# Side work of an attention kernel moved between engines and steps, and a last image laid out column by column

## The edit

Six things. The first mixing term of the wide bands and of the coarse bands, and the copies of the coarse weights, go from VectorE to ScalarE. The remaining mixing terms of the coarse bands are done one a step instead of three; those of the third fine band move from steps 12 to 14 to steps 17 and 18. VectorE scales the heads after the side work of a step instead of before. At the end ScalarE's last exponentials and TensorE's last transposes move ahead. The fine rows' result is kept in another order in DRAM: four stores of 16 KB instead of one of 64 KB, and one load instead of two. The residuals are added to the bands before the columns are combined, not to the combined columns; the combined image keeps the 32 channels of a column together, and TensorE reads the weights of a channel with a stride of 32 elements. The pieces of 8 channels now have three operations, and two trend additions stand between them instead of one.

```diff
-BAND_MIX_STEPS = {1: 1, 2: 12}
+BAND_MIX_STEPS = {1: 1, 2: 16}
-RESIDUAL_STEP = last_unit(pair_of(True, HALF, 0, 3)) + 7
-COLUMN_STEP = STEPS - 1
+COARSE_MIX_STEPS = {10: (0, 1), 11: (0, 2), 12: (1, 1), 13: (1, 2), 14: (2, 1), 15: (2, 2)}
-COARSE_WEIGHT_STEPS = {8: 0, 9: 1, 10: 2, 11: 3}
+COARSE_WEIGHT_STEPS = {5: 0, 6: 1, 7: 2, 8: 3}
-        fine_out = dram("fine_out", [BANDS, 4, 4, PART, CH])
+        fine_out = dram("fine_out", [BANDS, 4, 16, LINES, CH])
-        columns = lohi.rearrange("p (c j dj) -> p dj j c", c=CH, dj=2)
+        columns = lohi.rearrange("p (j dj c) -> p dj j c", c=CH, dj=2)
...
-                    sp.dma_start(fine_out[band][j].rearrange("r p c -> p r c"), lines(ring[:, 0:PART])).then_inc(done, 16)
+                    for part in range(4):
+                        dst = fine_out[band][j][CHUNK * part:CHUNK * (part + 1)].rearrange("s q c -> q s c")
+                        sp.dma_start(dst, lines(ring[QUARTER * part:QUARTER * (part + 1), 0:PART])).then_inc(done, 16)
...
-                for part in range(2):
-                    row = HALF * n + QUARTER * part + 8 * j
-                    src = fine_out[band][j].rearrange("s (part cp q) c -> part cp s (q c)", part=2, cp=2)[part]
-                    sp.dma_start(att_fine[row:row + 8, m], src).then_inc(s_fload[band], 16)
+                row = HALF * n + 16 * j
+                sp.dma_start(att_fine[row:row + 16, m], fine_out[band][j].rearrange("s q c -> s (q c)")).then_inc(s_fload[band], 16)
...
-            def add_attention():
-                nc.vector.scalar_tensor_tensor(out=half_rows(res_fine, 0)[:, 1], in0=half_rows(att_fine, 0)[:, 1], scalar=GAIN_FINE,
-                                               in1=half_rows(high, 0)[:, 0], op0=ALU.mult, op1=ALU.add).then_inc(s_fres, 1)
-            def neighbouring_columns(dj):
-                nc.vector.tensor_tensor(columns[:, dj], lines(res_fine[:, 0]), lines(res_fine[:, 1]),
-                                        (ALU.add, ALU.subtract)[dj]).then_inc(s_cols, 1)
-            def add_to_columns(m, dj, chans):
-                sign = -1.0 if m and dj else 1.0
-                to = half_rows(columns, 1)[:, dj, :, chans]
-                return nc.vector.scalar_tensor_tensor(out=to, in0=lines(half_rows(att_fine, 1)[:, m])[:, :, chans], scalar=sign * GAIN_FINE,
-                                                      in1=to, op0=ALU.mult, op1=ALU.add)
+            def add_attention(band, chans=slice(0, CH)):
+                n, m = places[band]
+                of = lambda a: lines(half_rows(a, n)[:, m])[:, :, chans]
+                given = of(res_fine) if n else lines(half_rows(high, 0)[:, band])[:, :, chans]
+                return nc.vector.scalar_tensor_tensor(out=of(res_fine), in0=of(att_fine), scalar=GAIN_FINE, in1=given, op0=ALU.mult, op1=ALU.add)
+            def last_columns(k):
+                chans = slice(CH // PIECES * k, CH // PIECES * (k + 1))
+                add_attention(2, chans).then_inc(s_last, 1)
+                dve.wait_ge(s_last, k + 1)
+                for dj, op in enumerate((ALU.add, ALU.subtract)):
+                    last = nc.vector.tensor_tensor(columns[:, dj, :, chans], lines(res_fine[:, 0])[:, :, chans], lines(res_fine[:, 1])[:, :, chans], op)
+                last.then_inc(s_lohi, 1)
...
-            for n in range(-4, STEPS + 3):
+            for n in range(-4, STEPS):
                 unit_step(n)
-            def last_attention(k):
-                for dj in range(2):
-                    last = add_to_columns(1, dj, slice(CH // PIECES * k, CH // PIECES * (k + 1)))
-                last.then_inc(s_lohi, 1)
+            dve.wait_ge(s_fload[0], 16 * 4)
+            add_attention(0).then_inc(s_fres, 1)
+            scale_heads(STEPS - 3)
+            dve.wait_ge(s_fload[1], 16 * 4)
+            dve.wait_ge(s_highmove, 32)
+            add_attention(1).then_inc(s_fres, 1)
+            scale_heads(STEPS - 2)
+            scale_heads(STEPS - 1)
...
             for k in range(PIECES):
-                last_attention(k)
-                if k == 1:
-                    add_trend(GROUPS - 1)
+                last_columns(k)
+                if k < 2:
+                    add_trend(GROUPS - 2 + k)
...
+            def first_terms(bands, mixed, level, g):
+                share = mix[:, level, BANDS * g:BANDS * g + 1]
+                return nc.scalar.activation(mixed, bands, ACT.Identity, scale=share)
+                if n == STEPS - 1:
+                    exponentials(n)
                 if segment_of(n - 2):
                     copy_attended(n - 2)
-                if segment_of(n):
+                if segment_of(n) and n < STEPS - 1:
                     exponentials(n)
+                if n in COARSE_WEIGHT_STEPS:
+                    coarse_weights(COARSE_WEIGHT_STEPS[n])
+                for g, step in BAND_MIX_STEPS.items():
+                    if n == step:
+                        first_terms(high[:, 0], mixed_fine[:, g], 0, g).then_inc(s_bandmix0, 1)
+                if n == COARSE_STEP + 3:
+                    copy(mixed_coarse[:, 0], bands_coarse[:, 0], 0.25).then_inc(s_cmixed, 1)
+                    for g in range(BANDS):
+                        first_terms(bands_coarse[:, 1], mixed_coarse[:, 1 + g], 1, g).then_inc(s_cmix0, 1)
...
-            outputs(STEPS - 3, 0)
-            outputs(STEPS - 3, 1)
             pe.wait_ge(s_sub, 2 * STEPS)
             mode_dft_product(HEAD_GROUPS)
             transposed_weights(STEPS - 1)
+            outputs(STEPS - 3, 0)
+            outputs(STEPS - 3, 1)
...
-                        last = mm(half_rows(bank, u)[:, SIZE * i:SIZE * (i + 1)], lohi[:, OWN * ch:OWN * (ch + 1)], spectral[:, ch],
+                        last = mm(half_rows(bank, u)[:, SIZE * i:SIZE * (i + 1)], lohi.rearrange("p (j c) -> p c j", c=CH)[:, ch], spectral[:, ch],
                                   start=True, stop=True)
```

More of the change, by code:

```diff
@@ L117, in stores_of @@
     seg = place_of(pair)[0]
-    return 1 if seg.rows else 2 * seg.parts
+    return (4 if seg.fine else 1) if seg.rows else 2 * seg.parts
 def loaded(pair):
@@ L332, in half_image @@
         s_cbands = sem("s_cbands")
+        s_bandmix0 = sem("s_bandmix0")
         s_cmix0 = sem("s_cmix0")
@@ L397, in half_image @@
         s_fres = sem("s_fres")
-        s_added = sem("s_added")
-        s_cols = sem("s_cols")
+        s_last = sem("s_last")
         s_lohi = sem("s_lohi")
@@ L484, in load_pair @@
                     if seg.length == HALF:
-                        src = fine[band].rearrange("i (wh j l) c -> wh j i (l c)", wh=2, j=4)[part][j]
+                        src = fine[band].rearrange("i (j part l) c -> part j i (l c)", part=2, j=4)[part][j]
                     else:
@@ L699, in mix_fine @@
             def mix_fine(k, g, cols, d):
-                if d:
+                if d == 1 and k >= PIECES:
+                    dve.wait_ge(s_bandmix0, g)
+                elif d:
                     dve.wait_ge((s_mix0, s_mix1)[d - 1], k + 1)
@@ L808, in center_weights @@
                                                scalar=-1.0 / CH, in1=src, op0=ALU.mult, op1=ALU.add).then_inc(s_wcenter, 1)
[L810 to L816, removed]
             def coarse_work(step):
@@ L826, in coarse_work, with coarse_mix @@
                     split_columns(coarse_sum[:, :], bands[0:2])
+                elif step == 2:
                     dve.wait_ge(s_cdiff, 1)
                     split_columns(coarse_diff[:, :], bands[2:4]).then_inc(s_cbands, 1)
[L829 to L837, removed]
+            def coarse_mix(g, d):
+                dve.wait_ge((s_cmix0, s_cmix1)[d - 1], g + 1)
+                bands = [bands_coarse[:, k] for k in range(1, 1 + BANDS)]
+                mix_term(mixed_coarse[:, 1 + g], bands, 1, d, g).then_inc((s_cmix0, s_cmix1, s_cmixed)[d], 1)
             def synthesis_work(step):
@@ L860, in synthesis_work @@
                         nc.vector.tensor_tensor(rows[:, m, half], cols[0], cols[1], (ALU.add, ALU.subtract)[m]).then_inc(s_cimg, 1)
-            def add_attention():
-                dve.wait_ge(s_fload[0], 16 * 8)
-                nc.vector.scalar_tensor_tensor(out=half_rows(res_fine, 0)[:, 1], in0=half_rows(att_fine, 0)[:, 1], scalar=GAIN_FINE,
-                                               in1=half_rows(high, 0)[:, 0], op0=ALU.mult, op1=ALU.add).then_inc(s_fres, 1)
-            def neighbouring_columns(dj):
[L870 to L873, removed]
-                nc.vector.tensor_tensor(columns[:, dj], lines(res_fine[:, 0]), lines(res_fine[:, 1]),
-                                        (ALU.add, ALU.subtract)[dj]).then_inc(s_cols, 1)
-            def add_to_columns(m, dj, chans):
-                sign = -1.0 if m and dj else 1.0
-                to = half_rows(columns, 1)[:, dj, :, chans]
-                return nc.vector.scalar_tensor_tensor(out=to, in0=lines(half_rows(att_fine, 1)[:, m])[:, :, chans], scalar=sign * GAIN_FINE,
```

(52 more changed lines are left out.)

## What the kernel has to compute

```python
cur, hps = x, []                       # x: (4, 128, 128, 32) f32
for _ in range(2):                     # two Haar levels
    w = dwt2(cur); hps.append(w[..., C:]); cur = w[..., :C]
cur = cur + 0.25 * axial_mhsa(cur, lp)                 # low band, 32 x 32
for l in (1, 0):                       # 32 x 32, then 64 x 64
    mixed = einsum('gd,bhwdc->bhwgc', mix_w[l], hps[l] as 3 bands)
    att = axial_mhsa(each mixed band, hp)
    cur = idwt2(cur, hps[l] + gain[l] * att)
# axial_mhsa: layernorm, q/k/v (4 heads of 32), softmax over columns, then rows
trend = moving_average(cur, 25, axis=1)
xf = rfft(cur - trend, axis=1)[:, :64]
out = trend + irfft(einsum('bmnc,cmk->bknc', xf, w_real + 1j * w_imag))
```

## Where the time went without the edit

| | |
|---|---|
| time, median of 3 (us) | 306.44 (306.2 to 308.46) |
| profiled execution (us) | 304.83, span of the slowest core 303.1 |
| spans of the 8 cores (us) | 299.2 to 303.1 |
| TensorE matmul busy | 260.9 us, 86% |
| VectorE busy | 240.4 us, 79% |
| ScalarE busy | 186.2 us, 61% |
| GpSimd busy | 145.8 us, 48% |
| chain that ended last | TensorE 68%, issue 11%, VectorE 9%, GpSimd 4%, DMA 4% |

### Its profile

How to read it: one execution, slowest core, us unless ns; L and a number is a source line. 1 busy time by engine, 2 the same in 40 slices (tenths; PEclk the granted TensorE clock), 3 DMA queues, 4 the chain that set the end, 5 groups by cost and what they waited for, 6 DMA issues and landing times.

```text
span 303.1 us, 13642 instructions; the slowest of 8 cores (299.2 to 303.1 us)
## 1 busy us (share of the span) xinstructions
PE 260.9 (86%) x5736; PEld 223.7 (74%) x5736; DVE 240.4 (79%) x437; ACT 186.2 (61%) x384; POOL 145.8 (48%) x226
## 2 busy tenths in 40 slices
PE   0897699986958889989999999999889999868864
PEld 0786578865756778778888888988779888757763
DVE  2899989899797996666677978657668899877875
ACT  2935567764635757665767778866668878636112
POOL 5374345583333564554654536556346656317400
PEclk9999979999889999999999999999999999979999
DMA  6960000731010001111112221222212211121103
GB/s 144 217 109 2 4 2 2 140 41 15 10 16 11 12 12 22 15 15 17 16 23 35 39 50 48 37 56 44 42 31 69 56 29 34 28 54 29 36 28 138
DMA packets 36248, 13.09 MB, mean 43 GB/s; under 512 B 31355, under 2 KB 33915, under 8 KB 36188
## 3 DMA queue, kind: packets, MB, share of 16 engines
q1 hardware_dynamic: 36188, 12.22, 20.3%
HBM read 6.71 MB, written 4.19 MB: 36 GB/s over the span
## 4 chain that ended last, share of the span: by engine, by line
PE 68%; issue 11%; DVE 9%; POOL 4%; DMA 4%; ACT 2%; SPq 1%; POOLq 0%; DVEq 0%
PE ps_pair L1214 14%; PE ps_score L1259 14%; PE ps_out L1305 14%; PE ps_score L1243 11%; PE ps_pair L1287 11%; PE ps_pair L1198 3%; DMA x_rows<-in_x 2%; DVE mixed_fine L697 1%; POOL head_pairs L654 1%; DVE high L689 1%; DVE row_sums L882 1%; DMA x_rows<-fine_out 1%; DVE high L716 1%; DMA fine_out<-out_ring 1%; POOL x_centered L627 1%
## 5 line engine op out<-in xcount | busy, mean ns | idle before, releaser
L971 ACT ACTIVATE prob_t<-ps_score 128x512 f32<-128x512 f32 x84 | 46.7, 595 | 42.9 <-PE ps_score L1259 42.9
L1259 PE MATMUL ps_score<-wide_in,prob 128*128 128x128 f32 x336 | 48.6, 288 | 17.2 <-issue 15.0
L1305 PE MATMUL ps_out<-w_out,u_t 128*128 128x132 f32 x384 | 60.5, 282 | 2.6 <-DVE by_head L795 1.2
L765 DVE TENSOR_REDUCE row_max<-ps_score 128x8 f32<-128x512 f32 x72 | 49.2, 683 | 12.4 <-PE ps_score L1243 12.4
L1214 PE MATMUL ps_pair<-z_t,w_score 128*128 128x128 f32 x384 | 55.3, 288 | 2.1 <-issue 1.1
L1259 PEld LDWEIGHTS ps_score<-wide_in,prob 128*128 128x128 f32 x336 | 39.2, 147 | 21.8 <-issue 21.3
L1305 PEld LDWEIGHTS ps_out<-w_out,u_t 128*128 128x128 f32 x384 | 51.7, 195 | 3.5 <-issue 2.4
L1243 PEld LDWEIGHTS ps_score<-z_t,q_t 32*64 32x64 f32 x3072 | 38.0, 132 | 19.5 <-issue 19.0
L1214 PEld LDWEIGHTS ps_pair<-z_t,w_score 128*128 128x128 f32 x384 | 47.4, 194 | 6.5 <-issue 1.9
L767 DVE TENSOR_TENSOR prob<-ps_score,row_max 128x512 f32<-128x512 f32 x72 | 49.8, 692 | 2.5
L1243 PE MATMUL ps_score<-z_t,q_t 32*64 32x64 f32 (+1 forms) x3072 | 44.5, 230 | 4.2 <-issue 2.5
(11 more groups left out here) (106 smaller groups left out, 293.3 us busy)
## 6 DMA issues: line engine op xcount, KB each, us to landing
x_rows<-in_x SPq DMA_DIRECT2D x8, 256.0 KB, 6.7
fine<-out_ring SPq DMA_DIRECT2D x48, 32.0 KB, 2.0
x_in<-fine SPq DMA_DIRECT2D x24, 64.0 KB, 2.5
out<-row_diffs SPq DMA_DIRECT2D x4, 256.0 KB, 2.3
fine_out<-out_ring SPq DMA_DIRECT2D x12, 64.0 KB, 1.8
x_rows<-fine_out SPq DMA_DIRECT2D x24, 32.0 KB
coarse_rows<-low SPq DMA_DIRECT2D x4, 128.0 KB, 3.2
x_rows<-high SPq DMA_DIRECT2D x2, 256.0 KB, 4.5
```

The costliest lines, as they stand in the source:

```text
L765: nc.vector.tensor_reduce(most[:, slots], src[:, slots], AX.X, ALU.max).then_inc(s_max, 1)
L971: copy = lambda out, src, scale=1.0: nc.scalar.activation(out, src, ACT.Copy, scale=scale)
L1259: last = nc.tensor.transpose(ps_score[:, half, PART * k:PART * (k + 1)], prob[:, u % 2, col:col + PART], identity)
L1305: last = mm(ps_out[:, head // 2, HEAD_OUT * (head % 2):HEAD_OUT * (head % 2 + 1)], u_t[:, u % 2, PART * head:PART * (head + 1)], w_out[:, ...
```

## Expected

VectorE was taken to set the pace in steps 7 to 14 and the tail, with TensorE full in the middle and late stages otherwise. 306.4 - 9 - 1 - 2 + 1.5 = 295.9 us; predicted 296 us, range 291 to 301.

## Measured

New time over old: 0.9467, so faster.

The changed kernel takes 290.99 us (median of 4, 289.49 to 299.19) against 306.32 us; by the undisturbed runs the ratio is 0.9467 (0.9404 to 0.9531), which is 16.3 us of 306.3. The highest of the four had one die at a lower clock and is not in the ratio.

The account below looks back on a forecast made before the run.

Parts of the forecast that it names:

- the main place: Where the change acts most: steps 7 to 14 and the tail, where VectorE was said to set the pace.
- the middle: From 60.86 to 110.89 us: eight VectorE steps of 6.25 us come to about 4.9; 10.8 us possible, 9 counted.
- The main cause: Steps 7 to 14: VectorE carries side work on top of the scores TensorE waits for; excess about 12.7 us.
- the cut: Steps 7 to 14: 10.8 us lowered to 9, since some steps still carry 1.2 us of side work.
- In the late stages TensorE is full: Middle and late stages of the kernel: TensorE said to be full; no gain counted there outside steps 7 to 14 and tail.
- The residual ahead of the last scores: Tail: the 1.47 us residual in front of the last scores goes; with TensorE's tighter last order, -2 us.
- the tighter order of TensorE at the end: Tail: TensorE's last order is tighter; counted together with the 1.47 us residual that goes, -2 us.
- The end: Behind the last load: longer last pieces with a trend more, strided weight reads and four stores for one cost +1.5 us.
- The first steps: Step 1: the first wide mixing term leaves VectorE, 1 us gained.
- The rival case: Middle only passes the wait to ScalarE and GpSimd (3 us won), tail costs 5 us: 308.5 us; slower by over 1% 0.03.

## Looking back

### Why the prediction was too small

The time came to 290.99 us against a forecast of 296 with a range from 291 to 301, just below it: the direction and the main place were right, the gain was a third too small. On the slowest core the span fell by 15.4 us where the forecast had 10.5. Nearly all of the 4.9 us between them lie in two terms: the middle, put at 9 us, gave 11.8, and the steps of the inverse transform, put at nothing, gave 2.2. Stretches below run from the start of TensorE's transposes in one step to that in another; each step has one group of them.

**The main cause held: VectorE's side work stood on the chain that TensorE waits for.** A step of VectorE ran in a ring: subtract the maxima, wait for the output products, scale the heads, side work, and only then the next maxima, which TensorE's next transposes wait for. Steps 6 to 15 fell from 54.74 to 42.98 us on the slowest core (53.8 to 43.0 in the median of the eight), three quarters of the 15.4 us. Two remedies are in the change, and each alone brings much of it. With only the heads' scaling put behind the side work, in the kernel before, this stretch took 48.3 us and the kernel 9.1 us less (ratio 0.9704). With all of the change but that order it took 44.4 us, and the kernel 10.0 us less (0.9673). Together they gave 43.0 us and 16.3 us less. Neither the load nor the order is the whole of it, and they do not add up in this stretch, since TensorE's own work sets a floor: 42.98 us are 4.78 us a step, near the 4.66 us that the quiet steps of the kernel before had taken.

**The sum of the middle was mis-sized: 9 us forecast, 11.8 measured.** It came from 10.8 us (eight steps of 6.25 us brought to 4.9), cut because some steps would still carry 1.2 us of side work. The steps came to 4.78 us, which is 1.0 us of the difference; the other 1.8 us are the cut, which failed. The step with 1.17 us of side work on VectorE took 4.86 us (from 66.44 to 71.30), as in its place in the step the work runs while TensorE makes the output products. The prediction named this place and did not count it.

**That the same work would take less time in its new place was not seen.** The prediction counted VectorE's waits and its side work, the latter at the durations of the kernel before. With the order alone, the eight steps from transposes 6 to 14 took 43.74 us on the slowest core instead of 50.03. VectorE's idle time in them fell by 3.6 us, about the 3.8 us that the waits ahead of its reciprocals had added up to. The other 2.7 us came from its busy time, with the same operations. Three mixing terms took 1.65 us instead of 2.32, a scaled copy of a coarse band 0.28 instead of 0.80. GpSimd in the kernel before, beside the three terms (85.32 to 87.64 us), and with the order alone, behind them (80.67 to 82.32 us):

```profile
85.86 0.90 POOL L654 TENSOR_TENSOR head_pairs<-by_head 128x256 f32<-128x256 f32 x1
```

```profile
83.30 0.72 POOL L654 TENSOR_TENSOR head_pairs<-by_head 128x256 f32<-128x256 f32 x1 [2.05 <-DVE by_head L795]
```

GpSimd adds the heads once VectorE has scaled them. So with the heads scaled first, its additions fell on VectorE's side work, and with the heads scaled last they come behind it. That this overlap is what made the operations longer is read from the traces; no run changed it alone.

A long step also came back to VectorE. Where TensorE's transposes took 1.80 and 1.94 us instead of 1.06, after 2.33 and 3.13 us of idle time, VectorE's wait for the output products behind them was 1.17 and 1.31 us instead of 0.33. These longer waits are part of the 3.8 us above.

**"In the late stages TensorE is full" failed for steps 41 to 45.** There VectorE does the inverse transform of the coarse bands, and these steps fell from 25.4 to 23.3 us. Timelines of VectorE and of TensorE in the kernel before:

```profile
259.44 0.26 DVE L790 RECIPROCAL recip<-ps_out 128x16 f32<-128x16 f32 x1 [0.33 <-PE ps_out L1305]
...
260.34 1.64 DVE L860 TENSOR_TENSOR image_coarse<-mid_coarse 64x256 f32<-64x256 f32 x2
```

```profile
263.40 1.06 PE L1259 MATMUL ps_score<-wide_in,prob 128*128 128x128 f32 x8 [0.97 <-issue]
```

VectorE waits, then does side work, and TensorE waits in its turn. VectorE after the change:

```profile
245.43 0.74 DVE L854 TENSOR_TENSOR image_coarse<-mid_coarse 64x256 f32<-64x256 f32 x2
246.09 0.24 DVE L794 RECIPROCAL recip<-ps_out 128x16 f32<-128x16 f32 x1
```

With the order put back this stretch took 25.4 us again, and with the order alone 23.6; so these 2.2 us are the order's. The two operations of the inverse transform took 0.74 us instead of 1.64; in the kernel before GpSimd added heads beside them (from 260.78 us). The forecast called all of the late stages full; its row for that, from 150 to 200 us, does not reach these steps.

**The residual ahead of the last scores came out right in part by luck:** 2 us were forecast, together with the tighter order of TensorE at the end, and 1.9 measured between transposes 45 and 46 (6.55 to 4.61 us). With the order in the step put back this stretch took 5.16 us. So 1.4 us go with the 1.47 us residual, and some 0.5 with the order, which was not in this term.

**The end was right in size and wrong in cause.** 1.5 us were added for longer last pieces, strided weights and four stores; 1.0 was measured from transposes 46 to the end (33.1 to 34.1 us). The pieces did grow: from the first to the last VectorE took 6.16 us (276.87 to 283.03) instead of 5.08 (293.37 to 298.45), 0.68 of it the second trend addition. But what cost most was a wait that the forecast did not see. The second band's residual was put ahead of the heads of the last unit but one, and VectorE waited 4.03 us for its load. That load was issued at 260.26 us, right behind the next pair's four stores (258.47 to 260.21 us), and landed at 263.59 us. With that residual behind the heads, the end took 29.3 us instead of 34.1 in the median of the eight cores, which is 3.7 us less than before the change. So the other changes at the end gained, and this wait spent it.

**The first steps** became 0.9 us shorter on the slowest core, but only 0.4 in the median of the eight (29.7 to 29.3), where 1 was forecast; with ScalarE's share back on VectorE the stretch 0 to 6 took 30.8 us instead of 29.3.

The rival case, in which the waits would only pass to ScalarE and GpSimd, did not come: ScalarE, with 4.8 us more work, was busy 32.76 of 40 us from 60 to 100 us, and TensorE was busy 38.96 of them. In the middle one step shows it: at step 9 ScalarE did the scaled copy and the three first terms (75.53 to 77.13 us), TensorE then waited 0.49 us for a copy of ScalarE's, and the step took 5.29 us, the longest of the middle.

### What to carry to other kernels

In a pipelined step, look for an engine that waits for the one that will wait for it: work put into that wait is free up to its length, and the same work behind it is paid in full. Price moved work by what it takes in its new place: here the same three terms took 2.32 us beside GpSimd's additions and 1.65 ahead of them. A residual that needs a load belongs behind everything that another engine waits for, as its wait is passed on to whatever stands behind it.

### What the runs showed of the hardware

- After idle times TensorE worked at a lower clock. In the kernel before, the transposes behind 2.33 and 3.13 us of idle time took 1.80 and 1.94 us instead of 1.06; the granted clock was 0.50 from 89 to 91 us, the lower of the two levels (1.2 of 2.4 GHz). In the changed kernel 4.05 us of idle time were followed by output products of 2.10 us instead of 1.17, and the granted clock was 0.60 from 264 to 268 and 0.54 from 268 to 272 us, near the same level. The Trainium skill, "TensorE: Matmul & The Clock Gate", section "What's actually happening", describes this as a gate that is throttled by default and released by activity; the rows agree.
- GpSimd's addition of heads took 2.18 to 2.64 us while VectorE ran operations with two SBUF inputs in the end of the kernel before. In the end of the changed kernel it took 0.72 and 0.73 us without them, and 1.64 us beside one (a residual of 1.21 us at 256.05 us). The Trainium skill, "GPSIMD Engine Reference", section "1. Specifications", has GpSimd share its SBUF interfaces with VectorE, with contention under such instructions; the rows agree.
- VectorE's operations were longer beside GpSimd's, too. Three mixing terms (128x256 each, two SBUF inputs) took 1.28 us with no GpSimd operation beside them, 1.65 with one of 0.61 us (both with the order alone) and 2.32 with three (in the kernel before).
- TensorE stopped where its own program had not come yet: in the kernel before on every core near 214 and 220 us, for 0.86 to 1.42 us, in the middle of its scores. It went on 1.28 to 1.57 us after a packet of 16 KB of the queue "instruction" had landed, and the two stops lie 256 TensorE instructions apart.
- Weights read with a stride of 32 elements loaded in 62 ns each (0.99 us for 16) where contiguous ones took 53 ns (0.85 us for 16): a fifth more. All 64 took 4.08 us instead of 3.47.
